# Moving the high-part copy of the LSTM state from VectorE to ScalarE

### Which function is being tuned?

```python
def step(carry, x_t):
    h, c = carry
    g = x_t @ Wih.T + h @ Whh.T + bias
    i, f, gg, o = jnp.split(g, 4, axis=-1)
    c = jax.nn.sigmoid(f) * c + jax.nn.sigmoid(i) * jnp.tanh(gg)
    h = jax.nn.sigmoid(o) * jnp.tanh(c)
    return ((h, c), None)
...
for p in range(1, MAX_SKIP + 1):
    nw = Tv // p
    wins = h[:, :nw * p, :].reshape(Bv * nw, p, Hd)
    last = _lstm_last(Wih[p - 1], Whh[p - 1], bih[p - 1], bhh[p - 1], wins)
    idx = jnp.arange(nw) * p + (p - 1)
    h = h.at[:, idx, :].set(last.reshape(Bv, nw, Hd))
```

### Which lines change?

The high copy of state k - 1 is issued by ScalarE in step k, behind the tanh of i and g (in steps 1 to 3 behind the tanh of the state as well) and ahead of those of f and o. VectorE's subtraction is issued behind its product of i and g of step k. `halves` moves out of VectorE's program without a change.

```diff
         @block.scalar
         def _(act):
-            credit(act, gate_tanh, state_tanh)
+            credit(act, gate_tanh, state_tanh, h2_hi)
+
+            def high(g, k):
+                wait(act, h2_done, g, k)
+                for src, dst in halves(h2[:, k % 2], k):
+                    last = act.copy(dst(0), src)
+                last.then_inc(h2_hi.sem, 1)
...
                     gate_tanhs(g, k, "ig")
                     if 0 < k < GB:
                         state_tanhs(g, k - 1)
+                    if 0 < k < K - 1:
+                        high(g, k - 1)
                     gate_tanhs(g, k, "fo")
...
         @block.vector
...
                 dve.scalar_tensor_tensor(hk[:, 0:w], gk[:, 3, 0:w], 1.0, gk[:, 2, 0:w], ALU.add, ALU.mult
                                          ).then_inc(h2_done.sem, 1)
+
+            def low(g, k):
                 wait(dve, h2_done, g, k)
-                for src, dst in halves(hk, k):
-                    last = dve.tensor_copy(dst(0), src)
-                last.then_inc(h2_hi.sem, 1)
                 wait(dve, h2_hi, g, k)
-                for src, dst in halves(hk, k):
+                for src, dst in halves(h2[:, k % 2], k):
                     last = dve.tensor_tensor(dst(1), src, f(dst(0)), ALU.subtract)
                 last.then_inc(h2_lo.sem, 1)
...
                     ins.then_inc((ig_done if s else state_done).sem, 1)
                     if 0 < k < GB:
                         output(g, k - 1)
+                    if 0 < k < K - 1:
+                        low(g, k - 1)
```

More of the change, by code:

```diff
@@ L907, in _, with halves @@
             body(NG - 1, False)
+        def halves(src, k):
+            p, s, q, w, _ = LSTM[k]
+            if s < p - 1:
+                return [(src[:, 0:columns(k)], lambda h: cell_s[:, k % 2, h, 0:columns(k)])]
+            if p == 1:
+                return [(src.rearrange("p (w s) -> p s w", s=2),
+                         lambda h: h_s[:, h, q].rearrange("p (s w) -> p s w", s=2))]
+            if p == 2:
+                both = src.rearrange("p (b w) -> p b w", b=2)
+                odd = lambda h: h_dozens[:, h, 2 * q:2 * q + 2, 1::2]
+                return [(both[:, :, FULL * 6:], lambda h: odd(h)[:, :, 0:REST, FULL]),
+                        (both[:, :, 0:FULL * 6].rearrange("p b (a r) -> p b r a", r=6),
+                         lambda h: odd(h)[:, :, :, 0:FULL])]
+            return [(in_windows(src, k), lambda h: h_dozens[:, h, 2 * q:2 * q + 2, s::p])]
         @block.scalar
         def _(act):
-            credit(act, gate_tanh, state_tanh)
+            credit(act, gate_tanh, state_tanh, h2_hi)
[4 more added lines that the diff above has]
+                last.then_inc(h2_hi.sem, 1)
             def gate_tanhs(g, k, which):
@@ L953, in _ @@
         def _(dve):
-            credit(dve, ig_done, fc_done, state_done, h2_done, h2_hi, h2_lo)
+            credit(dve, ig_done, fc_done, state_done, h2_done, h2_lo)
             norm.start_dve(dve)
             dve.wait_ge(cleared, 1)
[L958 to L972, removed]
             def output(g, k):
```

### What does the profiler show before the change?

One profiled execution on the slowest core, in us unless ns is written; L12 is line 12 of the kernel. 1 busy time (PEld: TensorE's weight loads), 2 busy tenths in 40 slices (PEclk: granted clock), 3 DMA queues, 4 the chain that ended last, 5 costly groups with the idle time before them and its releaser, 6 DMA issues. The chain is left out here.

```text
span 1420.4 us, 22494 instructions
## 1 busy us (share of the span) xinstructions
PE 1220.1 (86%) x6912; PEld 952.7 (67%) x6912; DVE 900.9 (63%) x2412; ACT 657.9 (46%) x1446; POOL 316.2 (22%) x366
## 2 busy tenths in 40 slices
PE   5789999999597998898899786396758999999996
PEld 3579898888485897697689576285644555555552
DVE  6813434343436777867777777634966777887886
ACT  2212020202024554553554453153217999998994
POOL 0044242421402211411410201341540011111112
PEclk9899999999879999999899897597868999999998
DMA  7000000000200000000000000200000000000001
GB/s 190 0 30 23 8 22 7 22 7 0 82 6 1 1 1 1 0 0 0 0 0 0 1 0 1 84 1 0 1 0 1 1 14 11 15 15 7 15 17 30
DMA packets 25513, 21.94 MB, mean 15 GB/s; under 512 B 2407, under 2 KB 20333, under 8 KB 25325
## 3 DMA queue, kind: packets, MB, share of 16 engines
q1 hardware_dynamic: 25452, 21.20, 5.0%
HBM read 17.00 MB, written 4.19 MB: 15 GB/s over the span
## 5 line engine op out<-in xcount | busy, mean ns | idle before, releaser
L1719 DVE CUSTOM_DVE_ANT_0 t_prob<-t_banks,t_mask 128x512 f32<-128x512 f32 x256 | 165.9, 686 | 61.9 <-PE t_banks L1784 61.9
L1792 PEld LDWEIGHTS t_banks<-ident,t_prob 128*128 128x128 f32 x1024 | 111.7, 141 | 122.6 <-issue 47.6
L1680 ACT ACTIVATE t_prob<-t_prob,t_low 128x512 f32<-128x512 f32 x256 | 185.8, 729 | 0.0
L919 ACT ACTIVATE d_gates<-d_banks,d_gate_bias 128x264 f32<-128x264 f32 (+2 forms) x312 | 161.4, 570 | 50.6 <-PE d_banks L100 40.0
L1792 PE MATMUL t_banks<-ident,t_prob 128*128 128x128 f32 x1024 | 151.0, 280 | 6.1 <-DVE t_prob_turned L1728 4.1
L1688 ACT COPY t_prob_turned<-t_banks 128x512 f32<-128x512 f32 x192 | 111.5, 581 | 10.5 <-PE t_banks L1792 10.2
L149 DVE TENSOR_SCALAR x_all<-ln_sum,ln_mean_var,ln_rstd 128x128 f32 (+1 forms) x256 | 72.9, 349 | 33.6 <-POOL ln_rstd L141 33.2
L506 ACT CAST base_split<-ps_base 128x512 fp32r<-128x512 f32 x32 | 18.8, 587 | 157.4 <-PE ps_base L100 157.4
L98 PE MATMUL d_banks<-d_h_dozens,d_wih_split 128*128 128x264 f32 (+1 forms) x208 | 66.5, 320 | 15.9 <-DVE d_h_dozens L996 9.9
L925 ACT ACTIVATE d_gates<-d_state 128x512 f32<-128x512 f32 (+2 forms) x88 | 45.7, 519 | 72.3 <-DVE d_state L1024 43.0
L1784 PE MATMUL t_banks<-t_qk 32*128 32x512 f32 x512 | 73.9, 647 | 1.9 <-DVE t_low L1719 1.9
(11 more groups left out here) (344 smaller groups left out, 3291.0 us busy)
## 6 DMA issues: line engine op xcount, KB each, us to landing
x_all<-in_x SPq DMA_DIRECT2D x16, 256.0 KB, 5.5
xt<-in_xT SPq DMA_DIRECT2D x16, 256.0 KB, 2.6
out<-x_all SPq DMA_DIRECT2D x16, 256.0 KB, 2.3
s_adjt<-in_adjT SPq DMA_DIRECT2D x1, 1024.0 KB, 5.8
s_adj<-in_adj SPq DMA_DIRECT2D x1, 1024.0 KB, 8.0
d_at<-in_adjT SPq DMA_DIRECT2D x1, 1024.0 KB, 5.2
d_wih<-in_WihT SPq DMA_DIRECT2D x1, 1024.0 KB, 4.8
e_adj<-in_adj SPq DMA_DIRECT2D x1, 1024.0 KB, 5.6
```

What stands on the lines that cost most here:

```text
L919: act.activation(gates[:, k % 2, GATE[gate], 0:columns(k)], ps[:, n % RING, 0:columns(k)], ACT.Tanh, bias=gate_b[:, p - 1, GATE[gate]:GATE ...
L1680: act.activation(prob[:, r % RING, h], prob[:, r % RING, h], ACT.Exp, bias=low[:, r % RING, h:h + 1], scale=-1.0, accum_out=sums[:, r // C ...
L1719: dve.tensor_tensor_reduce(prob[:, r % RING, h], ps[:, S + h], mask[:, r % C], 1.0, -BIG, ALU.add, ALU.min, low[:, r % RING, h:h + 1]).the ...
L1792: last = pe.transpose(ps[:, T + h % 2, k * P:(k + 1) * P], prob[:, r % RING, h, k * P:(k + 1) * P], ident[:])
```

### What were the times without the change?

| | us |
|---|---|
| time, median of 3 (range) | 1418.79 (1416.98 to 1419.01) |
| profiled execution, its time / its span | 1422.22 / 1420.4 |
| PE busy | 1220.1 (86%) |
| DVE busy | 900.9 (63%) |
| ACT busy | 657.9 (46%) |
| POOL busy | 316.2 (22%) |

### What was expected?

The prediction took TensorE as the limit mid-group, with costs where it waits for a state. Opening +10 us, joints +5 us and VectorE's relief -2 us summed to +13 us, giving 1432 us, range 1416 to 1446 us.

### Faster or slower?

| | before | after |
|---|---|---|
| time, median of 4, us | 1418.9 (1416.98 to 1420.27) | 1435.58 (1434.79 to 1437.61) |
| span of the profiled execution | 1420.4 | 1435.7 |
| DVE busy | 900.9 | 853.0 |
| ACT busy | 657.9 | 690.8 |
| PE busy | 1220.1 | 1221.9 |

A forecast was written before the change was run, and what follows sets the result against it.

The forecast's parts named there:

- The middle is free: Middle of a group: TensorE is busy 15.00 of 15 us, so moving the high copy to ScalarE brings and costs nothing.
- The opening costs +10 us: Four one-step LSTMs opening each group: 1.1 to 1.3 us more for two steps of each of four groups, about +10 us.
- The joints cost +5 us: First steps reading the state just made: later low part, 0.5 to 1 us at two joints per group, partly hidden, +5 us.
- VectorE's relief, -2 us: On VectorE: freed of a cast that GpSimd's copies sometimes stretch, -2 us.
- The rival, a faster last group: Last group, no units ahead: if VectorE's loop sets the step, 20 casts (8.6 us) go, about 1410 us; faster given 0.15.

### Why was the prediction right in its direction and size, and wrong in where the time goes?

The main cause: the low part of each new state is made later, behind ScalarE's i and g of the next step and VectorE's product of them. That costs nothing where TensorE has other work, and it costs time where a first step of the next LSTM has nothing else to begin with. A group has 22 steps: 0 to 3 for p = 1, 4 to 7 for p = 2, 8 to 13 for p = 3, 14 to 21 for p = 4. TensorE's wait at step 9, which reads the state of step 7, grew from 0.84 to 3.45 us. With only the four states moved that first steps of p = 3 and p = 4 read (those of steps 6, 7, 12 and 13), the kernel took 1445.64 us against 1418.68; with those and the last state of p = 1 put back and the fifteen others moved it took 1422.4.

- **The middle is free: held.** The prediction said that steps between the joints neither gain nor lose, as TensorE is busy without a break there. From step 10 to step 13 of the second group the start of the product of i and g ran 5.70, 5.71, 5.72 and 5.68 us late: no growth, though VectorE gave up a cast in each and ScalarE took one.
- **The opening costs +10 us: failed.** The prediction made product, state, ScalarE's copy, o, a convolution unit's eviction (ScalarE emptying its bank), i and g a cycle of 4.6 us (its terms add up to 4.5) where it read 3.48 before, and charged 1.1 to 1.3 us for two steps of each group. From the product of i and g of step 1 to that of step 2 it went from 3.00 to 4.24 us, the forecast growth. The next step took only 0.27 us more (3.48 to 3.75): it has no eviction, and its 3.48 us had held a product of 1.47 us where 0.69 is usual. The one after it took 1.23 us less (6.04 to 4.81), as the product of step 4 stood behind one subtraction instead of two casts and two subtractions. Of the 1.5 us by which TensorE restarted later, 1.0 us came back through the clock, 0.79 granted against 0.65 in the 7 us behind it. Over four groups opening and p = 2 made 1.9 us, though TensorE waited 6.2 us more there. With only the states of steps 0, 1 and 2 moved the ratio was 1.0011 with 1.00 inside the interval.
- **The joints cost +5 us: right in kind, too small.** The prediction counted one copy's detour, 0.5 to 1 us at each of two joints a group. From step 8 on 13.8 us were measured, of which 9.1 are TensorE's longer waits; the prediction had no term for the rest, of which 3.0 lie in the third group, where the granted clock behind the waits was lower. The joint of p = 3 was undersized: +2.6 us in each of the first three groups. The detour itself was larger than counted, as the copy stands behind a unit's eviction and i and g on ScalarE: with state 7 alone moved the wait grew by 1.7 us and the kernel took 1427.28 us against 1420.24. And the work for state 6 (copy and subtraction, 1.26 us each, in two strided parts) delays state 7 itself, 1.64 us in the changed kernel, before its own detour begins. The joint of p = 4 was oversized: +0.3 us of waiting in each of those groups, as a wait of 2.0 us for ScalarE to empty a bank already stood there. With the subtraction alone in the later place and all copies left on VectorE the kernel took 1432.69 us.
- **VectorE's relief, -2 us: not seen as a gain.** VectorE's busy time fell by 48 us. With the fifteen states away from the joints moved, the kernel was 3.7 us slower by the medians.
- **The rival, a faster last group (8.6 us off): did not happen.** It held only if VectorE's loop set the step there. TensorE did: before the change it was busy in all 12 us of the stretch of steps 16 to 19 (busy us by engine, granted clock):

```profile
859.50:871.50 12.00, 12.00 (x102) 12.00 (x101) 9.06 (x24) 8.02 (x22) 0.00 (x0) 1.00 0.00 1
```

Each of those steps took 3.02 us before and 2.92 after. VectorE's cast of 0.30 us was gone, and it waited for i and g instead.

The sum of +13 us came near the measured 16.7 us by luck: an opening term that was 8 us too large met a joint term that was 9 us too small, and part of the latter is a clock that the prediction did not have.

The Trainium skill, "Perfetto Trace Analysis", section "Optimizing Scalar/DVE Operations", says that offloading to ScalarE may make sense where VectorE is saturated. This trace agrees from the other side: VectorE was busy for 63% of the span, and what set the time was when the low part was ready, which the change made later.

### What carries over to other kernels?

Find the few consumers that have no other work to begin with when they need a value just made, and price a reordering there. In this kernel the later low part was free for every step that began with a product of its input, and it cost 2.6 us of waiting at step 9, which had nothing else, and 0.3 us at step 15, where TensorE was already waiting for something else. When a copy is put between the operations of a recurrence, it delays not only its own reader but the next state too; look at both, and at what stands ahead of the copy in its new queue. Before charging an idle gap on TensorE, look at which gaps are already there and what the clock does behind them: here 6 us of added waiting in the opening brought 1.9 us, and 9 us at the joints brought 13.8.

### What did the runs show of the hardware?

- The same wait of 3.45 us on TensorE left the granted clock of the next 7 us at 1.00 in one group and, after a wait of 3.42 us, at 0.76 in the next (both of the changed kernel), and at 0.57 behind 3.45 us in the kernel with four joint states moved. Waits of 2.0 us at step 15 were followed by 0.76 in the first three groups of the kernel before, and by 1.00, 0.76 and 1.00 with state 7 alone moved. The stretch is a mixture of the two levels, 1.2 and 2.4 GHz: the 352-column matmuls took 0.49 us at the lower and 0.32 at the higher. Why the same wait falls on either side is open; no run tried it. The Trainium skill, "TensorE: Matmul & The Clock Gate", Part 1, says that the throttled state is the default and activity releases it, and that the slow stretch at a kernel's start varies from run to run. This trace agrees with the first behind the waits (0.50 from 610.2 to 612.2 us with four joint states moved, while TensorE was busy, and full clock later), and shows such variation behind waits as well.
- The time of one and the same kernel goes with its clock. Of 19 executions of the kernel before, the fastest took 1414.35 us at a mean granted clock of 0.931 and the slowest 1423.54 us at 0.919. With the four joint states moved, three took 1445.61 to 1447.04 us at 0.906 and one 1432.53 us at 0.922.
- So a kernel with fewer states moved was slower (1445.64 against 1435.58 us) with 0.7 us more waiting on TensorE at the joints (25.7 against 25.0 us) and less in the opening (25.3 against 31.2).
- A high copy of 128x512 took ScalarE 0.65 us where VectorE took 0.43; in two strided parts it was 1.20 against 0.71 us.
